# Graph layer with expert weights, batch norm and row norm: the last two batches are normalised first, from PSUM, and their x rows load early

**Profile.** The page is one execution under the profiler, slowest core; times in us unless marked ns, Lnnn a source line. Parts: engine busy times, 40 slices in busy tenths (PEclk is TensorE's granted clock), DMA queues, the critical chain, the costliest instruction groups (busy, mean ns, idle before and its releaser), DMA issues.

```text
span 448.7 us, 6918 instructions
## 1 busy us (share of the span) xinstructions
PE 401.1 (89%) x1890; PEld 334.1 (74%) x1890; DVE 359.4 (80%) x821; ACT 241.3 (54%) x488; POOL 139.2 (31%) x166
## 2 busy tenths in 40 slices
PE   7879999999999999999999999999999997554640
PEld 6658888888888888888888888888888886444540
DVE  4887977777878687969687878778786489999995
ACT  4534263636454545454545454545453426899995
POOL 3353404040404040404040404040400006999960
PEclk9989999999999999999999999999999999989886
DMA  7743725343434343343425352535202679899998
GB/s 235 234 160 129 275 90 193 99 182 102 178 109 172 129 152 142 139 158 123 177 104 184 96 187 93 187 93 187 93 0 93 220 266 350 290 406 408 407 407 335
DMA packets 28316, 85.07 MB, mean 190 GB/s; under 512 B 2065, under 2 KB 2065, under 8 KB 24593
## 3 DMA queue, kind: packets, MB, share of 16 engines
q1 hardware_dynamic: 23952, 68.18, 42.0%
q0 software_dynamic: 4352, 16.78, 11.0%
HBM read 68.18 MB, written 16.78 MB: 189 GB/s over the span
## 4 chain that ended last, share of the span: by engine, by line
PE 76%; DVE 16%; issue 3%; DMA 2%; ACT 1%; POOLq 0%; DVEq 0%; POOL 0%; SPq 0%
PE bank L732 26%; PE bank L734 25%; PE bank L733 25%; DVE arena L695 7%; DVE arena L710 5%; DMA arena<-adj_t_dram 2%; DVE alo L492 1%; DVE xlo L492 1%; DVE arena L637 1%; PE bank L739 0%; ACT router_w_rows L463 0%; ACT ahi L359 0%; DVE row_stats L703 0%; ACT arena L440 0%; DVE bn_parts L570 0%
## 5 line engine op out<-in xcount | busy, mean ns | idle before, releaser
L732 PE MATMUL bank<-ahi,xhi 128*128 128x512 f32 x256 | 102.6, 401 | 5.7 <-DVE alo L492 3.8
L734 PE MATMUL bank<-ahi,xlo 128*128 128x512 f32 x256 | 100.4, 392 | 0.0
L733 PE MATMUL bank<-alo,xhi 128*128 128x512 f32 x256 | 100.2, 391 | 0.0
L732 PE MATMUL bank<-thi,whi 128*128 128x512 f32 x240 | 93.4, 389 | 0.0
L734 PE MATMUL bank<-thi,wlo 128*128 128x512 f32 x240 | 93.4, 389 | 0.0
L733 PE MATMUL bank<-tlo,whi 128*128 128x512 f32 x240 | 93.4, 389 | 0.0
L262 POOL DMA_DIRECT2D arena<-w_dram x16 | 12.4, 777 | 245.1 <-issue 245.1
L379 ACT ACTIVATE thi<-bank 128x512 fp32r<-128x512 f32 x64 | 38.0, 598 | 76.1 <-PE bank L734 75.6
L524 DVE TENSOR_TENSOR tlo<-bank,thi 128x512 fp32r<-128x512 f32 x64 | 43.7, 687 | 32.5 <-ACT thi L379 32.5
L369 ACT ACTIVATE whi<-arena 128x512 fp32r<-128x512 f32 x60 | 32.9, 620 | 67.8 <-DMA arena<-w_dram 67.8
L492 DVE TENSOR_TENSOR xlo<-arena,xhi 128x512 fp32r<-128x512 f32 x64 | 42.4, 717 | 24.9 <-ACT xhi L347 19.8
(11 more groups left out here) (90 smaller groups left out, 548.6 us busy)
## 6 DMA issues: line engine op xcount, KB each, us to landing
arena<-x_dram SPq DMA_DIRECT2D x30, 1024.0 KB, 5.5
arena<-w_dram POOLq DMA_DIRECT2D x16, 1024.0 KB, 5.8
arena<-adj_t_dram SPq DMA_DIRECT2D x14, 1024.0 KB, 4.8
out_dram<-arena SPq DMA_DIRECT2D x13, 1024.0 KB, 9.3
out_dram<-arena SPq DMA_DIRECT2D x12, 256.0 KB, 3.4
arena<-x_dram SPq DMA_DIRECT2D x8, 256.0 KB, 5.5
arena<-adj_t_dram SPq DMA_DIRECT2D x8, 256.0 KB, 5.5
router_w_rows<-router_wt_dram SPq DMA_DIRECT2D x1, 1024.0 KB, 6.8
```

What stands on the lines that cost most here:

```text
L732: nc.tensor.matmul(dst, shi, mhi, start=start, stop=False)
L733: nc.tensor.matmul(dst, shi, mlo, start=False, stop=False)
L734: return nc.tensor.matmul(dst, slo, mhi, start=False, stop=stop)
```

**Starting point.**

| | us |
|---|---|
| time, median of 3 | 450.77 (450.44 to 450.83) |
| the profiled execution, its own time | 450.58 |
| its span | 448.7 |
| PE busy | 401.1 |
| DVE busy | 359.4 |
| ACT busy | 241.3 |
| POOL busy | 139.2 |

**Computes.**

```python
# x (16, 512, 512), adj (16, 512, 512), expert_w (4, 512, 512), all float32
scores = x.mean(axis=1) @ router_w + router_b
top1 = jnp.argmax(scores, axis=-1)                 # one expert for each batch
support = jnp.einsum('bnh,bhk->bnk', x, expert_w[top1])
out = jnp.einsum('bnm,bmk->bnk', adj, support)
# mean and var of out over all rows of all batches of one expert
y = (out - mean[top1]) * rsqrt(var[top1] + 1e-5) * gamma[top1] + beta[top1]
z = x + relu(y)
return (z - z.mean(-1)) / sqrt(z.var(-1) + 1e-5)   # over the 512 features of a row
```

**Modification.** The batches of the second part are taken in the order 15, 14, 0, 1, ... 13. The outputs of batches 15 and 14 are not copied to SBUF (one chunk of 14 is, into a scratch tile): their statistics and affines read PSUM. The slots of x and adj are free once the last of each is split, and take the x rows of the first two batches of the second part from then on. ScalarE's loop over the batches is written out. Rows are laid on the partitions in fours (row 4p + c on partition p), and the weights are laid out in the same way by the host, so that x rows, stores and weights move in pieces of 8 KB for each partition instead of four of 2 KB; the host gives adj its columns in the matching order. The last three batches are still stored chunk by chunk.

```diff
+        order = [B - 1, B - 2] + list(range(B - 2))
+        early = {B - 1: [t_bank[c][:, :] for c in range(C)],
+                 B - 2: [o_bank[c][:, :] for c in range(C - 1)] + [junk[:, :]]}
+        def row_slot(p):
+            return X0 + p - 2 if p >= 2 else OUT0 + B - 2 + p
...
-                sp.dma_start(slot(X0 + j).rearrange("p (c h) -> p c h", c=C),
-                             x_rows[bass.ds(j, 1)].rearrange("b p c h -> (b p) c h")).then_inc(loaded_row[j], 16)
+                sp.dma_start(slot(row_slot(p)), x_by4[order[p]]).then_inc(loaded_row[p], 16)
...
+            sp.wait_ge(xlo_done, C * B)
+            sp.wait_ge(xsum_done, B)
+            load_rows(0)
+            sp.wait_ge(alo_done, C * B)
+            load_rows(1)
             sp.wait_ge(t_full, C * B)
             sp.wait_ge(loaded_w_last, 16)
-            load_rows(0)
-            load_rows(1)
+            load_rows(2)
+            load_rows(3)
             sp.wait_ge(o_full, C * (B - 1))
+            load_rows(6)
+            load_rows(7)
+            sp.wait_ge(o_full, C * B)
             load_rows(4)
             load_rows(5)
-            sp.wait_ge(o_full, C * B)
-            load_rows(2)
-            load_rows(3)
-            for j in range(2):
-                sp.wait_ge(aff_v, sum(AFF_DVE[:j + 1]))
-                sp.wait_ge(aff_a, C * (j + 1) - sum(AFF_DVE[:j + 1]))
-                load_rows(j + AHEAD)
...
-                    sp.dma_start(out_rows[j, :, c, :], slot(X0 + j, c)).then_inc(stored, 16)
+                    sp.dma_start(out_by4[order[p], :, c * H:(c + 1) * H], slot(row_slot(p), c)).then_inc(stored, 16)
...
-                pool.dma_start(slot(w_stage_last if last else w_stage).rearrange("p (c k) -> p c k", c=C),
-                               w_v[bass.ds(e, 1)].rearrange("e p c k -> (e p) c k")).then_inc(loaded_w_last if last else loaded_w, 16)
+                pool.dma_start(slot(w_stage_last if last else w_stage),
+                               w[bass.ds(e, 1)].rearrange("e p f -> (e p) f")).then_inc(loaded_w_last if last else loaded_w, 16)
...
-            keep(B - 2)
-            keep(B - 1, last=True)
+            act.wait_ge(racc_done, E * B)
+            act.wait_ge(o_full, C * (B - 1))
+            nc.scalar.activation(junk[:, :], o_bank[C - 1][:, :], ACT.Copy).then_inc(o_kept, 1)
...
-                    nc.scalar.activation(slot(T0 + j, c), slot(OUT0 + j, c), ACT.Identity,
+                    nc.scalar.activation(slot(T0 + p, c), early[j][c], ACT.Identity,
...
-                    nc.vector.bn_stats(st6[:, c, :], t_bank[c][:, :] if last else slot(OUT0 + i, c)).then_inc(bn_done, 1)
+                    nc.vector.bn_stats(st6[:, c, :], held[c] if held else slot(OUT0 + i, c)).then_inc(bn_done, 1)
...
-                    nc.vector.tensor_scalar(slot(T0 + j, c), slot(OUT0 + j, c), abb[:, 0, c, j:j + 1],
+                    nc.vector.tensor_scalar(slot(T0 + p, c), early[j][c], abb[:, 0, c, j:j + 1],
```

More of the change, by code:

```diff
@@ L39, in build @@
     adj_by4 = adj_t.rearrange("b (p c) n -> b p (c n)", c=C)
-    w_v = w.rearrange("e (c p) k -> e p c k", p=P)
-    x_rows = x.rearrange("b (c p) h -> b p c h", p=P)
-    out_rows = out.rearrange("b (c p) h -> b p c h", p=P)
+    out_by4 = out.rearrange("b (p c) h -> b p (c h)", c=C)
     with ExitStack() as ctx:
@@ L146, in build @@
         coef_done = sem("coef_done")
-        loaded_row = [sem(f"loaded_row{j}") for j in range(B)]
+        loaded_row = [sem(f"loaded_row{p}") for p in range(B)]
         aff_v, aff_a, aff_p = sem("aff_v"), sem("aff_a"), sem("aff_p")
@@ L197, in _, with load_rows @@
                 load_xa(i)
-            def load_rows(j):
-                sp.dma_start(slot(X0 + j).rearrange("p (c h) -> p c h", c=C),
-                             x_rows[bass.ds(j, 1)].rearrange("b p c h -> (b p) c h")).then_inc(loaded_row[j], 16)
[L203 to L208, removed]
+            def load_rows(p):
+                sp.dma_start(slot(row_slot(p)), x_by4[order[p]]).then_inc(loaded_row[p], 16)
@@ L211, in _, with store_rows @@
+            def store_rows(p):
+                sp.wait_ge(fin_done, FIN_DVE * (p + 1))
+                sp.wait_ge(fin_a, FIN_ACT * (p + 1))
+                sp.dma_start(out_by4[order[p]], slot(row_slot(p))).then_inc(stored, 16)
+            sp.wait_ge(xlo_done, C * B)
[3 more added lines that the diff above has]
+            load_rows(1)
             sp.wait_ge(t_full, C * B)
             sp.wait_ge(loaded_w_last, 16)
-            load_rows(0)
@@ L229, in _ @@
[L229 to L237, removed]
+            for p in range(2, B - AHEAD):
+                sp.wait_ge(aff_p, C * (p - 1))
+                load_rows(p + AHEAD)
+                store_rows(p - 2)
+            for p in range(B - AHEAD - 2, B - BY_CHUNK):
+                store_rows(p)
@@ L238, in _ @@
+            for p in range(B - BY_CHUNK, B):
                 for c in range(C):
-                    if c < FIN_DVE or j == B - 1:
-                        sp.wait_ge(fin_done, FIN_DVE * j + c + 1)
-                    else:
-                        sp.wait_ge(fin_a, FIN_ACT * j + c - FIN_DVE + 1)
-                    sp.dma_start(out_rows[j, :, c, :], slot(X0 + j, c)).then_inc(stored, 16)
+                    if c < FIN_DVE or p == B - 1:
+                        sp.wait_ge(fin_done, FIN_DVE * p + c + 1)
+                    else:
+                        sp.wait_ge(fin_a, FIN_ACT * p + c - FIN_DVE + 1)
+                    sp.dma_start(out_by4[order[p], :, c * H:(c + 1) * H], slot(row_slot(p), c)).then_inc(stored, 16)
@@ L296, in _ @@
             share = prod[:, 0:E * 2 * C * (B - FIRST)].rearrange("p (e s b) -> p e s b", e=E, s=2 * C)
-            spread = abb[:, :, :, FIRST:].rearrange("p s c b -> p (s c) b")
+            spread = abb[:, :, :, 0:B - FIRST].rearrange("p s c b -> p (s c) b")
             pool.wait_ge(coef_done, 1)
@@ L300, in _ @@
                 share, ab[:, :, :, :].rearrange("p e s c -> p e (s c)").unsqueeze(3).broadcast_to([P, E, 2 * C, B - FIRST]),
-                mask[:, :, FIRST:].unsqueeze(2).broadcast_to([P, E, 2 * C, B - FIRST]), ALU.mult).then_inc(spread_step, 1)
+                mask[:, :, 0:B - FIRST].unsqueeze(2).broadcast_to([P, E, 2 * C, B - FIRST]), ALU.mult).then_inc(spread_step, 1)
             for e in range(1, E):
@@ L305, in _, with affine @@
                                         ALU.add).then_inc(coef_done if e == E - 1 else spread_step, 1)
-            def affine(j):
-                q = j % 2
-                pool.wait_ge(turned, C * (j - 1))
+            def affine(p):
+                q, j = p % 2, order[p]
+                pool.wait_ge(turned, C * (p - 1))
                 for c in range(C):
@@ L379, in t_hi, with keep @@
                 nc.scalar.activation(thi[:, c, :], t_bank[c][:, :], ACT.Copy).then_inc(thi_done, 1)
-            def keep(i, last=False):
+            def keep(i):
                 for c in range(C):
[L383 to L388, removed]
+                    act.wait_ge(o_full, C * i + c + 1)
+                    nc.scalar.activation(slot(OUT0 + i, c), o_bank[c][:, :], ACT.Copy).then_inc(o_kept, 1)
             def step(i, keeps=True, first=False):
@@ L421, in _, with affine @@
             t_hi(B - 1, 3)
-            keep(B - 2)
-            keep(B - 1, last=True)
+            act.wait_ge(racc_done, E * B)
+            act.wait_ge(o_full, C * (B - 1))
+            nc.scalar.activation(junk[:, :], o_bank[C - 1][:, :], ACT.Copy).then_inc(o_kept, 1)
             act.wait_ge(var_done, 1)
             nc.scalar.activation(std[:, :, :], var[:, :, :], ACT.Sqrt, bias=eps[:, 0:1]).then_inc(std_done, 1)
-            def affine(j):
-                for c in range(AFF_DVE[j], C):
-                    nc.scalar.activation(slot(T0 + j, c), slot(OUT0 + j, c), ACT.Identity,
+            def affine(p):
+                j = order[p]
+                for c in range(AFF_DVE[p], C):
+                    nc.scalar.activation(slot(T0 + p, c), early[j][c], ACT.Identity,
@@ L433, in affine, with final @@
                                          bias=abb[:, 1, c, j:j + 1], scale=abb[:, 0, c, j:j + 1]).then_inc(aff_a, 1)
-            def final(j, q):
-                act.wait_ge(nmr_done, j + 1)
+            def final(p):
+                q = p % 2
+                act.wait_ge(nmr_done, p + 1)
                 for c in range(FIN_DVE, C):
-                    y = by_chunk[:, bass.ds((X0 + j) * C + c, 1), :].rearrange("p a n -> p (a n)")
+                    y = slot(row_slot(p), c)
                     nc.scalar.activation(y, y, ACT.Identity, bias=nmr[q][:, c:c + 1],
@@ L441, in final, with rows @@
                                          scale=rs[q][:, c:c + 1]).then_inc(fin_a, 1)
-            def rows(j, q):
+            def rows(p):
+                q = p % 2
                 for c in range(C):
[L446 to L452, removed]
+                    act.wait_ge(summed, C * p + c + 1)
```

(77 more changed lines are left out.)

**Forecast.** The prediction took the last 90 us to be bound by never-idle VectorE, then the last chunk's store landing about 4 us later. Gains of 0.3 + 0.7 = 1.0 us, and a little for fewer collisions, gave 449.5 us, range 447.6 to 451.0.

**Outcome.** About level: a run takes 0.43% less time than it did.

The changed kernel took 449.44 us (median of 14 runs, 448.42 to 450.30) where the kernel before took 451.13 us (14 runs beside it, 450.01 to 453.17). The ratio is 0.9957, with a 95% interval of 0.9942 to 0.9972: 0.43% faster, or 1.9 us of 451.13. The profiled execution of the changed kernel took 450.14 us, with a span of 448.3 us; that of before took 450.58 with a span of 448.7. So the two traces differ by only 0.4 us, less than the runs of one kernel do among themselves, and what they show has to be read by stages.

What follows compares the result with a forecast made beforehand.

Steps and rivals of the forecast that it cites:

- the likeliest side: Whole kernel: faster by over 0.2%, chance 0.58, against 0.30 within 0.2% and 0.12 slower.
- the sum's two terms: Last 90 us: 0.3 us from VectorE's affines reading PSUM and 0.7 us from the last stores landing sooner, together 1.0 us.
- may add a little: End of the kernel: larger packets may add a little to the last stores' 0.7 us; no size given.
- Copies off the path: Before ScalarE's square root: removing eight ScalarE copies gains nothing, as the last ends at 369.41 and VectorE's chain reaches 370.29.
- Affines from PSUM 0.3 us faster: After the batch norm coefficients: VectorE's five affines take 3.1 us from PSUM instead of 3.39 from SBUF, 0.3 us saved.
- Early loads take 5 us out of the full stretch: Two batches of rows load in 320 to 340 us, taking 2.1 MB, 5 us at 408 GB/s, out of 400 to 436.
- The last stores 0.7 us sooner: End of the kernel: with less queued on the DMA engines, the last stores land some 0.7 us sooner.
- The pace of the rows and the collisions: 16 batches of rows: VectorE does not wait for rows, batches keep some 4 us each, and it collides a little less with GpSimd.
- the hoped-for little: Stage of the rows: an unsized gain beyond 1.0 us from VectorE and GpSimd colliding less.
- the rival: Stage of the rows: worse overlap gives three more batches 2.5 us rescalings, not 1.45; kernel 452.8 us; slower had chance 0.12.

**Why the prediction was right, and which of its steps were wrong.**

**The outcome.** 449.5 us were predicted, with 447.6 to 451.0 as the range and faster as the likeliest side. The kernel took 449.44 us against 451.13, a ratio of 0.9957 (0.9942 to 0.9972), so 1.9 us faster. Direction and range hold, but the main cause had been called small, and of the sum's two terms one has the wrong sign and the other came out at 0.25 us in place of 0.7 in the one pair of traces. That 449.5 and 449.44 nearly agree is luck: the terms gave a gain of 1.0 us and a little more, from the 450.77 us that the kernel before had taken in three runs, and 1.9 was measured from 451.13.

**The main cause is the larger pieces.** With the rows, stores and weights in pieces of 8 KB and nothing else changed, the kernel took 449.53 us, a ratio of 0.9965 (0.9951 to 0.9980): 1.6 of the 1.9 us (by the medians alone, 1.0 of 1.7). With the pieces put back to 2 KB and the rest of the change kept, the gain fell to 0.8 us (449.94 us, a ratio of 0.9983), so they are worth 1.1 to 1.6 us. The weights alone in pieces of 8 KB gave 0.9989 (0.9976 to 1.0002), 0.5 us, not told apart from nothing, so how much of it is theirs is not known. The prediction had it that larger packets "may add a little" to the gain at the end. In the stage of the rows the DMA engines are full, and their rate rose from 408 GB/s to 424 to 426, by 4%, as 14.7 MB went in 2,017 packets in place of 7,380. In 380 to 400 us, where the engines are not yet full, the rates are alike (341 and 342 GB/s); for the 18.4 MB that the changed kernel moves after 400 us the higher rate is an estimated 1.7 us of transfer time (18.4 MB / 408 GB/s = 45.1 us, against 43.4 us at 424 GB/s). The Trainium skill, "DMA: Bandwidth & Descriptors", section "Why small descriptors are slow (HBM only)", has a fixed cost of about 3 cycles for each packet and 32 bytes of descriptor for each operation, at 32 bytes a cycle. An estimate by it, 68 cycles for 64 of data at 2 KB and 260 for 256 at 8 KB, is a rate 4.6% higher; the trace agrees, with 4%.

**Why transfers count, when VectorE never waits for them.** The last store has to land, and the transfers before it can hold it up. Without two of the 16 loads of x rows (2.1 MB less) the kernel before took 449.56 us, a ratio of 0.9967 (0.9956 to 0.9978), while the changed kernel without the same two took 449.30 us, 0.9968 (0.9954 to 0.9982), which is no better than with them. So less to load helps the kernel before and not the changed one, whose DMA engines are at 51% in 440 to 441 us, where they were at 102%. In the traces the kernel before ends 3.61 us after the start of its last rescaled chunk without the two loads and 4.52 with them, the changed kernel 4.2 to 4.3 us after it either way. VectorE's stage of the rows was also 1.2 us shorter in the trace of the kernel before without them, so the queue is the likeliest way and not shown as the only one. The end with a queue was seen most plainly with only the weights in larger pieces: VectorE was 0.84 us faster through the rows than in the kernel before, and from the first addition of rows to the end of the span it still took 73.3 us, as before.

**Copies off the path: right.** The eight ScalarE copies of the last two batches' outputs, which the change removes, were said to cost nothing. From the last statistics operation to ScalarE's root it is 2.21 us with and without them.

**Affines from PSUM 0.3 us faster: wrong in sign.** The changed kernel reads the outputs of the last two batches for the affine (scale and shift) from PSUM. The prediction took the 0.63 us of a statistics operation on PSUM for each of VectorE's five affines and so 3.1 us in place of 3.39. They took 3.68 us, 0.29 more, and so in each of the four traces with this source (3.68 to 3.69), where the four with SBUF have 3.39. The duration of another operation on the same memory was no measure of this one. The Trainium skill, "VectorE: DVE Perf Modes", section "Why PSUM operands drop a tier", says that an operand in PSUM holds float32 operations to the plain rate, as the two-port mode needs both SBUF read ports. The traces agree: from PSUM each affine took 0.80 us, and from SBUF the shortest took 0.54. That the five differ by only 0.29 us together is because the first from SBUF, which starts beside a GpSimd operation of 0.95 us, took 1.28; from PSUM none took longer than 0.81, though the first starts beside the same operation.

**Early loads take 5 us out of the full stretch: wrong.** Two batches of x rows, 2.1 MB, were to load in 320 to 340 us and so be missing from the stretch 400 to 436 us, in which the DMA engines are full. They did load where the DMA engines had been idle (152 GB/s in 320 to 340 us, before 31). But the ninth batch's rows wait for the slot of an output whose affine GpSimd makes near 379 us, early loads or not. So the engines idled instead: 2 GB/s in 376 to 380 us where it had been 346. By the rates of the stretches, 25.8 MB were left to move after 380 us before (341 GB/s over 20 us, 408 over 20, 407 over 20, 381 over 4 and 200 over the last 6) and 25.2 MB in the changed kernel (342 over 20, 424 over 20, 388 over 16, 352 and 279 over 4 each, 193 over 6), 0.6 MB less and not 2.1: an estimated 1.5 us at 408 GB/s, not 5. With pieces back at 2 KB and the early loads kept, the engines were full at 407 GB/s until 436 us as before, and the kernel took 449.94 us, a ratio of 0.9983 (0.9974 to 0.9993). With late loads and the rest of the change it was 0.9977 (0.9963 to 0.9991): what the early loads add is some 0.9 us, and not resolved.

**The last stores 0.7 us sooner: right in kind, its size open.** From the start of the last rescaled chunk to the end of the span it is 4.52 us in the trace before and 4.27 in the changed kernel's, so 0.25 us sooner in this pair. It is 5.37 us in the trace where VectorE was early, 4.36 with the whole change but pieces of 2 KB, where VectorE was nearly as early (68.03 us for the stage, against 67.92), 3.61 in the kernel before without two loads, and 4.12 to 4.27 us in all four traces with rows and stores in pieces of 8 KB. So what a shorter queue saves depends on how early VectorE is done, which the one trace of before could not show.

**The pace of the rows and the collisions: right, but for the hoped-for little.** The batches were to keep their pace of some 4 us, with a little won where VectorE and GpSimd slow each other less, and the rival was three more slow rescalings. The stage of the rows took 68.84 us against 68.76, the rescalings of three chunks 27.19 us against 27.11. The feared worse overlap did not come, nor did less collision.

**What stays open.** Why the changed kernel's last stores are not quicker still: though its queue ran empty at times before the last stores, it needs 4.27 us from the last rescaled chunk on (4.12 to 4.27 in the four traces), where the kernel before without two loads needed 3.61, and in 441 to 444 us its DMA engines move 314 GB/s at a share of 98%, before 377 GB/s at 99%. How the 1.9 us split between the last landing and VectorE's pace cannot be read from single traces: over the eight traces the last statistics operation starts between 366.97 and 369.40 us, though the kernel before and the one without two loads, 1.3 us apart there, do the same up to that point. The parts measured alone, 1.6 us for the pieces and 0.8 for the rest, add to 2.4 where both together gave 1.9, within their intervals. In the traces the time from the first addition of rows to the end of the span fell from 73.3 us to 73.1 with the change and to 72.7 with the pieces alone, much less than the runs' 1.9 and 1.6 us.

**What to carry to other kernels.**

In a stage where the DMA engines are full and the last thing is a store, the size of the pieces counts even if no compute engine waits for data: take away some traffic, and see whether the end moves. Loading early helps only if the loads behind it can move up as well; look for the slot that the next load waits for. And price an operation on PSUM by the same operation, not by its neighbour.

**What the runs showed of the hardware.**

The DMA engines moved 408 GB/s in pieces of 2 KB and 424 to 426 GB/s in pieces of 8 KB, loads and stores mixed, in 400 to 420 us. Of five affines in a row (tensor and scalars, 128x512 float32) on VectorE each took 0.80 us from PSUM; from SBUF the first, beside a GpSimd operation, took 1.28 us and the others 0.54 to 0.64 (3.68 and 3.39 us for the five). The execution time of one kernel varied by up to 3 us from run to run (449.64 to 452.30 us over 33 runs of the kernel before, 448.04 to 451.16 over 12 of the change with late loads), more than the 1.9 us that the change brings.
